# Causal attention on one core: scores of two heads side by side in 64-row halves of TensorE, with the rest of a group's work dealt over six slots

## The chip, the cores and the metric

The kernel runs on one core of one Trainium2 chip. The metric is the device time of one execution in microseconds (us). The engines are named as in the profile: PE (TensorE matmul), PEld (its weight loads), DVE (VectorE), ACT (ScalarE), POOL (GpSimd) and SP (SyncE, which here only issues DMAs). PSUM has eight banks of 128 x 512 fp32, and `PS[:, n, :]` is bank n.

## The reference, cut to what matters

Two layers on x of shape (8, 512, 256): causal attention with 16 heads of 16 and a gated MLP, a residual sum, then a long convolution and a mixture of experts. The change touches the attention alone:

```python
xn = _layernorm(x)
q, k, v = ...                      # einsum('btd,ed->bte', xn, w_qkv), 16 heads of 16
scores = jnp.einsum('bqhd,bkhd->bhqk', q, k) * SCALE
scores = scores + causal_bias      # -10000 above the diagonal
attn = jax.nn.softmax(scores, axis=-1)
out = jnp.einsum('bhqk,bkhd->bqhd', attn, v)
...
return jnp.einsum('btd,ed->bte', out, w_out)
```

## The kernel before, in words

The first part of the program treats the eight batch rows (b) in turn, called blocks here: the first block, a loop over six, and the last. The order of work on each engine is written out by hand in that engine's own function, and semaphores join them. Within a block PE does the rest of this block's MLP, the scores of the first heads between the query and key projections of the next block, then `attention` (L524), then the value projection of the next block, the output projection and again the MLP. Behind the eight blocks come the convolution and the experts, which the change does not touch.

**Precision.** q and k are split into a rounded part and a remainder (HI, LO). A score is hi·hi + hi·lo + lo·hi, done as one product over 48 rows: `qs` and `ks` hold three copies of 16 rows each, and `stack` on SP (L267) gathers them by DMA from `qk_parts` in DRAM. Rows 64 and 65 of `qs` carry minus the row maximum of each query in two parts, against ones in `ks`, so that the transposed product comes out with its maximum subtracted. `qs` and `ks` have 96 rows.

**Groups.** The 16 heads go in four groups (g) of four. For each group there are these steps:

1. Six score units (`unit`, L456): query tile 3 for heads 0 and 1, then for heads 2 and 3, the same for tile 2, then tile 1 for four heads and tile 0 for four heads. Every head has one product of q against the keys it can see (512, 384, 256 or 128 columns) and one product that adds the causal mask on the last 128 columns (L479, L480). Two pairs of banks take turns.
2. DVE takes the row maximum of each unit out of PSUM (`maxima`, L862), splits the 16 columns into two parts (L872), PE turns them into rows (`maxima_as_rows`, L483, four products), DVE copies the rows to `mrow` (L882), and SP sends them by two DMAs into rows 64 and 65 of `qs` (L297).
3. Transposed scores (`transposed_scores`, L492): one head at a time, four products into banks 4, 5 and 6 (the fill of those three banks). ACT takes the exponential of each bank into `PT` (`exps`, L679), POOL zeroes the upper triangles (`masks`, L1002).
4. Value products (`values`, L510): 16 products of a group in one piece, the four heads in four 32-column parts of PE, into bank 7, which ACT copies (`keep_heads`, L691).

In stage s of `attention`, PE does the score units of group s, the transposed scores of group s-1 and the value products of group s-2, in a fixed order. Stage 4 has no units; there the first products of the next block's MLP (`gate_up`, L385) stand between the heads. Stage 5 has only the value products of the last group. On SP, the row DMAs of group g come first and then `stack` of group g-1 for the next block, which waits until that group's transposed scores are done.

Of the kernel before, what the change touches and what calls it, by code (L numbers as in the profile page):

```python
# [15 lines left out]
P = 128  # L16
# [11 lines left out]
KS = 96  # L28
# [10 lines left out]
M0 = 64  # L39
# [13 lines left out]
def program(nc, x, wqkvT, woutT, wguT, wdT, wg1, bg1, wg2, bg2, winT, bin_, short, wo2, bo2, fw1, fb1, fw2, fb2,  # L53
# [16 lines left out]
    with ctx:  # L70
# [27 lines left out]
        ident16 = keep("ident16", [P, P], F16)  # L98
        mask16 = keep("mask16", [P, P], F16)
# [9 lines left out]
        zeros = keep("zeros", [P, T])  # L109
# [5 lines left out]
        qs = keep("qs", [KS, NH, T], F32R)  # L115
        ks = keep("ks", [KS, NH, T], F32R)
        V = keep("V", [P, NT, NH, 2 * HD])
        G = keep("G", [P, NT, C])
        Mneg = keep("Mneg", [P, 2, NT, GH])
        Mhi = keep("Mhi", [P, NT, GH], F32R)  # L120
        Mparts = keep("Mparts", [P, NT, 2, GH])
        mrow = keep("mrow", [2 * GH, T])
# [41 lines left out]
        w_in = sem("w_in"); w_ms = sem("w_ms"); w_zero = sem("w_zero"); w_hi = sem("w_hi"); w_done = sem("w_done")  # L164
        with nc.Block() as block:
# [13 lines left out]
            @block.gpsimd  # L179
            def _(pool):  # L180
                pool.memset(mask16[:, :], 0.0).then_inc(w_ms, 1)
                pool.memset(neghalf[:, :], -0.5)
                pool.memset(V[:, :, :, :], 1.0)
                pool.wait_ge(w_ms, 1)
                pool.affine_select(out=mask16[:, :], in_=mask16[:, :], compare_op=ALU.is_ge, fill=MASK, base=0,
                                   pattern=[[-1, P]], channel_multiplier=1).then_inc(w_ms, 1)
                pool.memset(f(ks[:, :, :]), 0.0).then_inc(w_zero, 1)
                pool.wait_ge(w_zero, 1)
                pool.memset(f(ks[M0:M0 + 2, :, :]), 1.0)

            @block.scalar
            def _(act):
                act.wait_ge(w_in, 16 * 9)
                for hi, src in ((Wqkv, st_qkv), (Wout, st_out), (Wg1, st_g1)):
                    act.activation(hi[:, HI, :, :], src[:, :, :], ACT.Copy).then_inc(w_hi, 1)
                act.activation(Wd[:, :, :], st_d[:, :, :], ACT.Copy)
                act.activation(ident16[:, :], ident[:, :], ACT.Copy).then_inc(w_done, 1)

            @block.vector
            def _(dve):  # L200
                dve.memset(zeros[:, :], 0.0)
                dve.memset(f(qs[:, :, :]), 0.0)
                dve.wait_ge(w_in, 16 * 9)
                for n, (w, src) in enumerate(((Wqkv, st_qkv), (Wout, st_out), (Wg1, st_g1))):
# [11 lines left out]
        UNITS = ((3, (0, 1), 512), (3, (2, 3), 512), (2, (0, 1), 384), (2, (2, 3), 384),  # L216
                 (1, (0, 1, 2, 3), 256), (0, (0, 1, 2, 3), 128))
# [3 lines left out]
        PIECES = (((0, 0, 0),), ((1, 0, 512), (3, 384, 896)), ((2, 0, 1024),))  # L221
        WIDTH = (512, 512, 256)
        COL = {0: 0, 1: 512, 2: 1024, 3: 896}

        def slot_of(g, u):

            if g == 0:
                return 2 if u % 2 == 0 else 4
            return 2 * (((NU + 1) * g + u + 1) % 2)

        def scores_of_unit(slot, u):

            qt, heads, keys = UNITS[u]
            if keys > 256:
                return [PS[:, slot + n, 0:keys] for n in range(2)], PS[:, slot:slot + 2, 0:keys]
            if keys == 256:
                both = PS[:, slot:slot + 2, :].rearrange("p a (b k) -> p (a b) k", b=2)
                return [PS[:, slot + n // 2, 256 * (n % 2):256 * (n % 2) + 256] for n in range(4)], both
            return ([PS[:, slot, 128 * n:128 * n + 128] for n in range(4)],
                    PS[:, slot, :].rearrange("p (a k) -> p a k", a=4))  # L240
# [5 lines left out]
        STACKED = 16 * 7  # L246
# [5 lines left out]
        with nc.Block() as block:  # L252
            @block.sync
            def _(sp):
# [12 lines left out]
                def stack(b, g):  # L267

                    at_least(sp, S["st_ps"], 48 * (b - 1) + 12 * (g + 1))
                    if g % 2 == 0:  # L270
                        sp.wait_ge(S["spilt"][g // 2], 32 * (b + 1))
                    sp.dma_start(f(qs[M0:M0 + 2, GH * g:GH * g + GH, :]),
                                 zeros[0:2, :].unsqueeze(1).to_broadcast([2, GH, T])).then_inc(S["stack_in"][g], 16)
                    for n, (dst, parts) in enumerate(((qs, Q_PARTS), (ks, K_PARTS))):
                        for blk, part in enumerate(parts):
                            sp.dma_start(
                                f(dst[HD * blk:HD * blk + HD, GH * g:GH * g + GH, :]),
                                qk_parts[n, g // 2, 64 * (g % 2):64 * (g % 2) + 64, part, :].rearrange(
                                    "(h d) t -> d h t", d=HD)).then_inc(S["stack_in"][g], 16)
# [17 lines left out]
                def rows_of_maxima(b, g):  # L297
                    sp.wait_ge(S["mrow_sb"], NG * b + g + 1)
                    for r in range(2):
                        sp.dma_start(f(qs[M0 + r:M0 + r + 1, GH * g:GH * g + GH, :]),  # L300
                                     mrow[GH * r:GH * r + GH, :]).then_inc(S["m_in"], 16)
# [39 lines left out]
            def _(pe):  # L341
# [114 lines left out]
                def unit(b, g, u):  # L456
# [9 lines left out]
                    elif g == 1 and u == 0:  # L466
                        pe.wait_ge(S["qk_lo"], 4 * up_to(b + 2))
                        pe.wait_ge(S["g_sb"], 2 * (b + 1))
                    elif u == 0:
                        pe.wait_ge(S["maxed"], NU * (NG * b + g))  # L470
                    elif u == 1:
                        pe.wait_ge(S["mrow_sb"], NG * b + g)
                    else:
                        pe.wait_ge(S["maxed"], NU * (NG * b + g) + u - 1)
                    qt, heads, keys = UNITS[u]
                    places, _ = scores_of_unit(slot, u)
                    for j, out in zip(heads, places):
                        hd = GH * g + j
# [1453 lines left out]
```

## Time and profile before

| | us |
|---|---|
| median of 3 runs (1380.56 to 1395.79) | 1385.74 |
| the profiled execution | 1385.04 |
| its span, first to last instruction | 1383.2 |
| PE busy in it | 1046.8 (76%) |
| DVE, ACT, POOL busy | 780.8, 495.4, 350.5 |
| transposes of xn for the next block, in block 5 and in the next (start) | 546.99 and 639.16 |

The six blocks of the loop are alike to some hundredths of a microsecond, and one of them (the one whose first group's maxima are turned at 560.38) is read as the sample. Busy time of an engine says little by itself: a group is read by when its maxima are turned into rows (L487), once a group, and by what PE did between two of them. The granted clock is a share of full speed: 1.00 is 2.4 GHz and 0.50 is 1.2 GHz.

### The profile page before, as it was taken

Reading aid. Unit: us, or ns where it says so; the run is one execution under the profiler, and the core shown is the slowest. Engines: PE = TensorE matmul, PEld = TensorE weight load, DVE = VectorE, ACT = ScalarE, POOL = GpSimd, SP = SyncE. Lnnn points to the kernel's source line nnn. Section 1 sums busy time; section 2 is a strip of 40 time slices with the busy share of each in tenths; the row PEclk is TensorE's granted clock in tenths of the full one; section 3 lists DMA queues with packets and bytes.
Section 4 is the critical chain, followed back from the end, with each engine's and each line's share of the span. In section 5 each row is a group of like instructions: output and inputs, shape, how many; then the busy total and the mean of one; then the engine's idle time right before and its main releaser. Section 6 shows DMA issues by size and latency. Waiting matters only on the chain. (4 is left out here: it accounts for less than half of the span.)

```text
span 1383.2 us, 21340 instructions
## 1 busy us (share of the span) xinstructions
PE 1046.8 (76%) x6548; PEld 808.4 (58%) x6549; DVE 780.8 (56%) x1506; ACT 495.4 (36%) x876; POOL 350.5 (25%) x601
## 2 busy tenths in 40 slices
PE   1769899999998999999989853699999818777000
PEld 1646776766766767667666541587888716555000
DVE  4255464664754646647545436388778745554345
ACT  1324445445344454453443512343334232222000
POOL 5102313213123132121231302023432310000774
PEclk9968979989989899899896865799999959999555
DMA  3923534536335345363341113233222144444454
GB/s 120 157 89 49 125 115 73 154 85 126 137 47 117 122 72 153 85 126 137 47 102 62 42 61 128 106 123 110 95 99 76 54 151 148 159 159 143 159 181 150
DMA packets 98007, 153.77 MB, mean 111 GB/s; under 512 B 9587, under 2 KB 73267, under 8 KB 95796
## 3 DMA queue, kind: packets, MB, share of 16 engines
q1 hardware_dynamic: 87604, 132.34, 35.6%
q0 software_dynamic: 6144, 16.79, 3.6%
q10 hardware_dynamic: 4224, 4.19, 0.9%
q8 instruction: 20, 0.33, 0.1%
q14 instruction: 15, 0.12, 0.0%
HBM read 84.08 MB, written 68.16 MB: 110 GB/s over the span
## 5 line engine op out<-in xcount | busy, mean ns | idle before, releaser
L869 DVE TENSOR_REDUCE Mneg<-PS 128x2 f32<-128x1024 f32 (+2 forms) x192 | 197.3, 1043 | 97.7 <-PE PS L480 95.9
L688 ACT ACTIVATE PT<-PS 128x512 f32<-128x512 f32 (+1 forms) x384 | 171.6, 535 | 194.0 <-PE PS L506 193.3
L479 PE MATMUL PS<-ks,qs 96*128 96x256 f32 (+3 forms) x512 | 175.2, 426 | 2.8 <-DVE xnT L798 1.5
L506 PE MATMUL PS<-qs,ks 96*128 96x512 f32 (+3 forms) x512 | 133.6, 381 | 13.0 <-DMA qs<-mrow 7.7
L1008 POOL TENSOR_TENSOR idle_p<-neghalf 128x1 f32<-128x1 f32 x128 | 24.9, 194 | 422.0 <-ACT PT L688 422.0
L480 PE MATMUL PS<-mask,ident 128*128 128x128 f16 x512 | 126.3, 253 | 0.0
L479 PEld LDWEIGHTS PS<-ks,qs 96*128 96x128 f32 x512 | 117.2, 231 | 14.3 <-issue 6.8
L506 PEld LDWEIGHTS PS<-qs,ks 96*128 96x128 f32 x512 | 98.1, 214 | 36.7 <-ACT PT L688 15.8
L348 PE MATMUL PS<-xnT,Wgu 128*128 128x512 f32 x384 | 96.9, 396 | 3.8 <-ACT V L633 2.4
L1014 POOL TENSOR_SCALAR_AFFINE_SELECT PT<-PT 128x256 f32<-128x256 f32 x256 | 98.4, 409 | 0.0
L519 PE MATMUL PS<-PT,V 128*32 128x512 f32 (+3 forms) x1024 | 81.2, 460 | 10.4 <-POOL PT L1014 10.4
L1725 PE MATMUL PS<-Wes,xbT 128*128 x504 | 84.0, 303 | 1.0 <-DVE yb L1764 0.6
L999 POOL TENSOR_TENSOR h<-h,h 128x512 fp32r<-128x512 f32 x40 | 51.1, 1286 | 128.8 <-ACT h L652 128.8
L480 PEld LDWEIGHTS PS<-mask,ident 128*128 128x128 f16 x512 | 55.3, 108 | 48.2 <-issue 27.2
L815 DVE SCALAR_TENSOR_TENSOR h<-PS,sil 128x512 f32<-128x512 f32 x48 | 32.4, 688 | 83.9 <-ACT sil L645 73.1
L348 PEld LDWEIGHTS PS<-xnT,Wgu 128*128 128x128 f32 x384 | 69.0, 188 | 18.2 <-ACT V L633 2.8
L1627 POOL DMA_INDIRECT slots_in<-xrows,posb x64 | 72.1, 1127 | 20.7 <-issue 20.7
L1711 PE MATMUL PS<-ident,xb 128*128 128x128 f32 x168 | 36.4, 302 | 51.9 <-PEq L1652 26.3
L1725 PEld LDWEIGHTS PS<-Wes,xbT 128*128 128x128 f32 x504 | 67.3, 193 | 11.2 <-issue 2.0
L1136 PE MATMUL PS<-v,Fwd 128*128 128x256 f32 x432 | 58.2, 298 | 17.5 <-DVE v L1286 15.1
L1815 POOL DMA_INDIRECT yg<-slots_out,posc x64 | 65.1, 1018 | 18.7 <-issue 18.3
L1742 ACT ACTIVATE xbT<-PS 128x256 fp32r<-128x256 f32 x84 | 32.3, 384 | 102.5 <-PE PS L1711 102.4
(208 smaller groups left out, 1840.7 us busy)
## 6 DMA issues: line engine op xcount, KB each, us to landing
qs<-qk_parts SPq DMA_DIRECT2D x96, 128.0 KB
ks<-qk_parts SPq DMA_DIRECT2D x96, 128.0 KB
slots_in<-zeros SPq DMA_DIRECT2D x8, 1344.0 KB, 8.1
xb<-slots_in SPq DMA_DIRECT2D x28, 384.0 KB, 3.3
slots_out<-yb SPq DMA_DIRECT2D x28, 384.0 KB, 2.5
qk_parts<-qhl SPq DMA_DIRECT2D x16, 512.0 KB, 2.6
qk_parts<-khl SPq DMA_DIRECT2D x16, 512.0 KB, 2.6
xn2T_parts<-xn2T SPq DMA_DIRECT2D x8, 1024.0 KB, 3.9
```

Of the source, the lines that this page charges most:

```text
L348: last = pe.matmul(out, lhs(i, c), rhs(j, c), start=last is None, stop=n == 0)
L479: pe.matmul(out, qs[:, hd, P * qt:P * qt + P], ks[:, hd, 0:keys], start=True, stop=False)
L480: last = pe.matmul(out[:, keys - P:keys], ident16[:, :], mask16[:, :], start=False, stop=True)
L506: last = pe.matmul(PS[:, 4 + n, col:col + T - P * kt], ks[:, hd, P * kt:P * kt + P], qs[:, hd, P * kt:T], start=True, stop=True)
L519: last = pe.matmul(PS[32 * j:32 * j + 32, 7, P * kt:T], V[:, kt, GH * g + j, :], PT[:, g % 2, j, COL[kt]:COL[kt] + T - P * kt], start=kt = ...
L688: act.activation(PT[:, g % 2, j, 512 * n:512 * n + width], PS[:, 4 + n, 0:width], ACT.Exp, scale=SCALE).then_inc(S["exped"], 1)
L869: dve.tensor_reduce(out=Mneg[:, 0, qt, heads[0]:heads[-1] + 1], in_=all_of, op=ALU.max, axis=AX.X, negate=True).then_inc(S["maxed"], 1)
L1014: last = pool.affine_select(out=blocks, in_=blocks, compare_op=ALU.is_ge, fill=0.0, base=0, pattern=[[0, 2], [1, P]], channel_multiplier=-1)
L1136: last = pe.matmul(PS[:, bank + 2 * half + q_ // 2, C * (q_ % 2):C * (q_ % 2) + C], Fwd[:, i, kc, P * q_:P * q_ + P], src[:, j, 2 * half + ...
L1627: pool.indirect_dma_start(slots_in, bass.IndirectOffsetOnAxis(posb[:, t, k:k + 1], axis=0), xrows[:, t, :], None).then_inc(U["sent"], 16)
L1725: ins = pe.matmul(PS[:, HALF + u % HALF, 0:C], xbT[:, u, a, c, :], Wes[:, z, c, bass.ds(expert * C, C)], start=n == 0, stop=n == 5)
L1815: pool.indirect_dma_start(yg[:, e, k, t, :], None, slots_out, bass.IndirectOffsetOnAxis(posc[:, e, t, k:k + 1], axis=0)).then_inc(X["got"] ...
```

## The change

Heads now go in pairs. `qs` and `ks` have 128 rows and eight places: head 2m lies in rows 0 to 63 and head 2m+1 in rows 64 to 127 of place m, each with 48 rows of parts and two rows for the maximum (`KP`, `KM`). Products of the two heads stand one behind the other, on different row halves and into different banks. Scores use 48 rows, transposed scores 50. The causal mask becomes, per half, two products of 64 rows with 64 (or 2 x 64) columns, 24 mask products a group where there were 16. The maxima are turned by one product of 32 columns instead of four of 8, into bank 0, and copied as 32 x 128 instead of 8 x 512. The transposed scores come in six steps a group, two heads in each, through banks 4, 5 and 6 in rotation, and lag two slots behind the units, so that the last two steps of a group fall into the next stage. The value products are cut into three pieces, in slots 3, 4 and 5.

```diff
-        UNITS = ((3, (0, 1), 512), (3, (2, 3), 512), (2, (0, 1), 384), (2, (2, 3), 384),
-                 (1, (0, 1, 2, 3), 256), (0, (0, 1, 2, 3), 128))
+        UNITS = ((3, (0,), 512), (3, (1,), 512), (2, (0,), 384), (2, (1,), 384),
+                 (1, (0, 1), 256), (0, (0, 1), 128))
...
+        LAG = 2
+        def fill_at(s, k):
+            return (s - 1, k - LAG) if k >= LAG else (s - 2, k - LAG + NU)
+        def bank_of(fill):
+            return 4 + fill % 3
...
                 def stack(b, g):
-                    sp.dma_start(f(qs[M0:M0 + 2, ...]), zeros...)
-                            sp.dma_start(f(dst[HD * blk:HD * blk + HD, GH * g:GH * g + GH, :]), ...)
+                            for half in range(2):
+                                sp.dma_start(f(dst[at:at + HD, 2 * g:2 * g + 2, :]), src[half])
...
                 def unit(b, g, u):
+                    for n, pr in enumerate(pairs):
+                        for half in range(2):
+                            at = rows_of(half, KP)
+                            pe.matmul(PS[:, slot + half, width * n:width * n + keys],
+                                      qs[at, 2 * g + pr, P * qt:P * qt + P], ks[at, 2 * g + pr, 0:keys], ...)
+                    for h_ in range(2):
+                        for half in range(2):
+                            at = rows_of(half, KH)
+                            last = pe.matmul(diagonal, maskT[h_][at, :], eye64[at, :]..., ...)
...
                 def transposed_scores(b, g, step):
+                    pair, n = 2 * g + step // 3, step % 3
+                    if step == 0:
                         pe.wait_ge(S["m_in"], 32 * (NG * b + g + 1))
+                    for half in range(2):
+                        fill = fill_of(pair, n, half)
+                        if fill >= 3:
+                            pe.wait_ge(S["exped"], 48 * b + fill - 2)
+                        for kt, col in FILLS[n]:
+                            last = pe.matmul(PS[:, bank_of(fill), col:col + T - P * kt], ks[...], qs[...], ...)
...
                 def attention(b, last):
                     for s in range(1, NG + 2):
+                        for k in range(NU):
+                            if s < NG and k != 1:
+                                unit(b, s, k)
+                            if k == 1 and 1 < s <= NG:
+                                maxima_as_rows(b, s - 1)
+                            g, step = fill_at(s, k)
+                            if 0 <= g < NG:
+                                transposed_scores(b, g, step)
+                            if s < NG and k == 1:
+                                unit(b, s, k)
+                            if s == NG and 2 <= k and not last:
+                                gate_up(b + 1, ((k - 2) // 2,), (k % 2,))
+                            if s >= 2 and k >= 3:
+                                values(b, s - 2, ((0,), (1,), (2, 3))[k - 3])
...
                 def parts_of_maxima(b, g):
-                    dve.tensor_copy(Mhi[:, :, :], Mneg[:, 0, :, :]).then_inc(S["mhi"], 1)
+                    dve.tensor_copy(Mparts[:, :, HI, :, :], Mneg[:, :, :, :]).then_inc(S["mhi"], 1)
-                    dve.tensor_copy(Mparts[:, :, HI, :], f(Mhi[:, :, :]))
...
                 def rows_of_maxima(b, g):
-                    dve.tensor_copy(mrow[:, :], PS[0:2 * GH, slot, :]).then_inc(S["mrow_sb"], 1)
+                    dve.tensor_copy(mrow[:, :], PS[0:2 * GH * NT, MT_BANK, 0:P]).then_inc(S["mrow_sb"], 1)
```

`unit` 1 of a group now waits for the copied rows of the group before, since both use bank 0. POOL's masks wait for the last step of their pair. The constants in the setup follow (two mask tiles, a 64-column identity, ones in rows 32 to 63 of each half of `ks`), and the zero DMA in `stack` and the zeroing of `qs` are gone.

## Rows read from the trace of the kernel before

**Rows 1.** Windows, a stage each: length, busy PE PEld DVE ACT POOL, PEclk, DMA.
```profile
560.38:573.82 13.44, 12.53 (x64) 9.75 (x64) 8.70 (x14) 6.50 (x14) 2.73 (x9) 0.75 0.17 70
573.82:587.05 13.23, 12.53 (x89) 8.03 (x88) 7.46 (x10) 6.25 (x15) 3.63 (x12) 0.86 0.45 62
587.05:598.84 11.79, 11.08 (x89) 7.40 (x89) 7.46 (x10) 5.84 (x14) 3.63 (x12) 1.00 0.49 70
598.84:613.10 14.26, 12.64 (x104) 7.82 (x104) 3.92 (x22) 8.33 (x17) 4.55 (x15) 1.00 0.57 87
```
**Rows 2.** Timeline of PE in the third stage: start, length, line, operation, [wait].
```profile
588.03 0.50 PE L479 MATMUL PS<-ks,qs 96*128 96x512 f32 x1
...
588.41 0.47 PE L479 MATMUL PS<-ks,qs 96*128 96x512 f32 x1
...
589.67 0.23 PE L480 MATMUL PS<-mask,ident 128*128 128x128 f16 x1
589.83 2.36 PE L519 MATMUL PS<-PT,V 128*32 128x512 f32 x32
...
594.31 0.34 PE L479 MATMUL PS<-ks,qs 96*128 96x384 f32 x1
...
594.83 0.36 PE L479 MATMUL PS<-ks,qs 96*128 96x256 f32 x1
...
595.82 0.88 PE L506 MATMUL PS<-qs,ks 96*128 96x512 f32 x4
596.53 0.22 PE L479 MATMUL PS<-ks,qs 96*128 96x128 f32 x1
...
597.20 0.94 PE L506 MATMUL PS<-qs,ks 96*128 96x512 f32 x4
598.84 1.04 PE L487 MATMUL PS<-ident,Mparts 128*8 128x128 f32 x8 [0.70 <-DVE Mparts L879]
```
**Rows 3.** Windows of 2 us around falls and returns of the clock (columns as in Rows 1).
```profile
564.00:566.00 2.00, 1.10 (x7) 0.96 (x7) 1.67 (x2) 0.57 (x2) 0.00 (x0) 1.00 0.01 4
...
568.00:570.00 2.00, 2.00 (x11) 1.62 (x10) 0.96 (x1) 0.05 (x1) 0.91 (x3) 0.50 0.00 0
...
576.00:578.00 2.00, 2.00 (x8) 1.03 (x7) 1.25 (x2) 0.00 (x0) 0.00 (x0) 0.64 0.01 4
...
738.00:740.00 2.00, 0.79 (x4) 0.51 (x5) 1.09 (x5) 0.00 (x0) 0.00 (x0) 0.50 0.00 0
...
764.00:766.00 2.00, 2.00 (x21) 1.19 (x13) 0.00 (x0) 0.35 (x1) 0.00 (x0) 0.70 0.00 0
```
**Rows 4.** Part 5 of the page: groups by line, busy us, mean ns | idle before.
```profile
L869 DVE TENSOR_REDUCE Mneg<-PS 128x2 f32<-128x1024 f32 (+2 forms) x192 | 197.3, 1043 | 97.7 <-PE PS L480 95.9
L688 ACT ACTIVATE PT<-PS 128x512 f32<-128x512 f32 (+1 forms) x384 | 171.6, 535 | 194.0 <-PE PS L506 193.3
...
L519 PE MATMUL PS<-PT,V 128*32 128x512 f32 (+3 forms) x1024 | 81.2, 460 | 10.4 <-POOL PT L1014 10.4
```
**Rows 5.** Timeline of the last block, from its fourth stage.
```profile
784.66 0.68 DVE L886 COPY mrow<-PS 8x512 f32<-8x512 f32 x1 [1.13 <-PE PS L487]
...
787.86 0.90 PE L506 MATMUL PS<-qs,ks 96*128 96x512 f32 x4 [0.55 <-DMA qs<-mrow]
...
794.38 0.19 POOL L1008 TENSOR_TENSOR idle_p<-neghalf 128x1 f32<-128x1 f32 x1 [0.57 <-ACT PT L688]
794.52 0.77 POOL L1014 TENSOR_SCALAR_AFFINE_SELECT PT<-PT 128x256 f32<-128x256 f32 x2
795.43 4.26 PE L519 MATMUL PS<-PT,V 128*32 128x512 f32 x32 [1.73 <-POOL PT L1014]
```
**Rows 6.** Timeline of SP and DVE: a stack's issues; the first block's next x.
```profile
512.06 1.36 SPq L276 DMA_DIRECT2D ks<-qk_parts  x3
...
56.81 0.43 SPq L257 DMA_DIRECT2D xin<-x  x1
...
72.61 1.40 DVE L765 BATCH_NORM_STATS2 stats<-xin 128x6 f32<-128x256 f32 x4 [11.34 <-DMA xin<-x]
```

More of the change, by code:

```diff
@@ L27 @@
 MASK = -10000.0 / SCALE
-KS = 96
+KH = 64
+KP = 48
+KM = 50
 HG = 64
@@ L214, in program, with rows_of, fill_of @@
         S = {n: sem("s_" + n) for n in names.split()}
[L216 to L217 removed]
+        UNITS = ((3, (0,), 512), (3, (1,), 512), (2, (0,), 384), (2, (1,), 384),
+                 (1, (0, 1), 256), (0, (0, 1), 128))
         NU = len(UNITS)
         BANK = (0, 2, 4, 6, 4, 6)
[L221 removed]
+        FILLS = (((0, 0),), ((1, 0), (3, 384)), ((2, 0),))
         WIDTH = (512, 512, 256)
         COL = {0: 0, 1: 512, 2: 1024, 3: 896}
+        MT_BANK = 0
         def slot_of(g, u):
[L227 to L240, printed above, removed]
+            if u % 2 == 0:
+                return 2
+            return 4 if g == 0 else 0
+        def rows_of(half, n):
+            return slice(KH * half, KH * half + n)
+        def fill_of(pair, n, half):
+            return 6 * pair + 2 * n + half
+        LAG = 2
[3 more added lines that the diff above has]
+            return 4 + fill % 3
         S["mhi"] = sem("s_mhi")
@@ L298, in rows_of_maxima @@
                     sp.wait_ge(S["mrow_sb"], NG * b + g + 1)
-                    for r in range(2):
-                        sp.dma_start(f(qs[M0 + r:M0 + r + 1, GH * g:GH * g + GH, :]),
-                                     mrow[GH * r:GH * r + GH, :]).then_inc(S["m_in"], 16)
+                    for half in range(2):
+                        at = KH * half + KP
+                        sp.dma_start(f(qs[at:at + 2, 2 * g:2 * g + 2, :]),
+                                     mrow[16 * half:16 * half + 16, :]).then_inc(S["m_in"], 16)
                 def clear_slots(b):
@@ new lines, in unit @@
+                    for h_ in range(2):
+                        for half in range(2):
+                            at = rows_of(half, KH)
+                            diagonal = PS[:, slot + half, :].rearrange("p (n k) -> p n k", n=len(pairs))[
+                                :, :, keys - P + KH * h_:keys - P + KH * h_ + KH]
+                            last = pe.matmul(diagonal, maskT[h_][at, :],
+                                             eye64[at, :].unsqueeze(1).to_broadcast([KH, len(pairs), KH]),
+                                             start=False, stop=h_ == 1, skip_group_check=True)
@@ L702, in attention @@
                     for s in range(1, NG + 2):
-                        if s == NG + 1 and not last:
-                            silu_of_gate(b + 1, 0)
-                            silu_of_gate(b + 1, 1)
-                        for j in range(GH):
-                            if s <= NG:
-                                exps(b, s - 1, j)
-                            if j == 1 and s >= 2:
-                                keep_heads(b, s - 2)
+                        for k in range(NU):
+                            g, step = fill_at(s, k)
+                            if 0 <= g < NG:
+                                exps(b, g, step)
+                            if k == 1 and s >= 3:
+                                keep_heads(b, s - 3)
+                    if not last:
+                        silu_of_gate(b + 1, 0)
+                        silu_of_gate(b + 1, 1)
+                    keep_heads(b, NG - 1)
                 def split_output(b):
```

181 lines of the change are left out of this document (85 added, 96 removed).

## The prediction

> **What bounds the kernel now.** I read the page first: PE 76% busy, DVE 56%, an average over unlike stages. The windows of one block's attention [rows 1] say more: from the turning of the first group's maxima to the end of the last value products it takes 13.44 + 13.23 + 11.79 + 14.26 = 52.7 us, eight times over, 422 of the 1383 us. In the third stage PE is busy 11.08 of 11.79 us, DVE 7.46 and ACT 5.84: PE sets a group's time. The timeline of PE [rows 2] splits it: a 512-column score with its mask takes 0.38 (588.03 to 588.41), two heads of 384 columns 0.52, four of 256 columns 0.99 (to 595.82), four of 128 columns 0.67, so the units take 4 x 0.38 + 2 x 0.52 + 0.99 + 0.67 = 4.2; a head's transposed scores 0.71, four 2.8; the values 2.36; the turning 1.04 and a wait of 0.70 for DVE. That is 11.1, the rest are small waits. Stages 1 and 2 hold the same or less work and take longer because the granted clock falls: 1.00 at 564 to 566, 0.50 at 568 to 570, back within 576 to 578 [rows 3], so 0.75 and 0.86 over the two stages [rows 1].
>
> **PE's work after the change.** No row shows two row halves at work together, so units and fills are bounded. Below: perfect overlap, 2.1 and 1.4. Above: none, 4.2 + 8 more mask products at half of a 0.17 pair (0.67 / 4) = 4.9, and 2.8. Nearest is the value row: four heads in four column parts of PE, 32 products of 0.46 mean [rows 4] in 2.36 [rows 2] where one behind the other they would take 14.7. So parts do run together, and I take 2.7 and 1.7, short of perfect because each head keeps its own weight loads. Values stay 2.36 but come in three pieces between products of another shape. The step from the last mask to the values (589.67 to 589.83) is 0.16, which bounds a change of shape from above (below nothing); four more changes are at most 0.64, I take 0.4. The Trainium skill, "TensorEngine Tiling (Array Packing)", Key Properties, says that a change of tiling mode drains the engine, which speaks against the change, and under Theoretical Speedup gives up to 2x for a contraction of 64 rows; by an exact 2x and no drain a group would be about 1 us shorter than my sum, and only the 0.16 bears on the drain here. One turning of 32 columns in place of four: 0.3, a quarter (bounds 0.26 and 1.04). PE's sum per group: 2.7 + 1.7 + 2.8 + 0.3 = 7.5 against 11.1.
>
> **The chain that then binds.** Turning, copy, DMA, first fill: 0.3; the copy has 128 columns instead of 512, 0.3 (bounds 0.17 and 0.68, row 784.66 [rows 5]); from the copy's end at 785.34 to the fill at 787.86 is 2.52, a DMA that PE waited for; with twice the pieces I take 2.6 (bounds 2.5 and 4). With hand-overs the first fill stands 3.4 behind its turning. Today two units and all value products lie in that time. Now PE has only the last fill of the group before, units 1 and 2: about 1.2, so about 1.9 us idle a group. Behind the first fill come five fills (1.4), units 3, 4, 5 and the next 0 (1.8) and the values (2.8): 6.0. A group is 3.4 + 6.0 = **9.4 us** at full clock. DVE has 197.3 / 32 = 6.2 of maxima [rows 4], some 0.8 of splitting and copying (one small copy fewer): 7.0, ACT 171.6 / 32 = 5.4 + 0.6: neither binds. The first stage has no values: PE 6.6 with the idle time, and DVE's chain sets it, 3.4 to the first fill and then three reductions, the splits and the waits between: 9.2.
>
> **The tail is longer.** Today the value products of group 2 and the first MLP piece fill the wait for the DMA in stage 4. Now nothing does: 3.4 idle but for one fill. Then six fills 1.7, MLP pieces (12.64 busy [rows 1] less 2 x 2.36, 4 x 0.71 and 1.04) 4.0, values 2.8: 11.9. Steps 4 and 5 of the last group come last, so both heads of a pair end together: exponentials 0.6, then POOL's masks for two heads one behind the other, each 0.19 + 0.77 and a hand-over [rows 5], 2.1, where today one is left. Then the values, 2.4: **17.0 against 14.26**.
>
> **Edits that I cost at nothing, or nearly.** The first turning of a block now waits until DVE has split the last key projection: +1.0 (one DVE pass of 1.04 [rows 4]) to -1.0 (shorter units before it); I take +0.3. `stack` issues 12 DMAs for 7, each 0.45 of SP (1.36 for three [rows 6]), 2 us more a group; the row DMAs of the next group queue behind them but come a group, 9 us, later; if that cover went, the first fill would come later one for one. In the first block the next x is loaded behind 48 issues instead of 28, so some 7 us after 56.81; its bytes landed only by 72.61 behind the same stack bytes [rows 6], so 0 (bounds 0 and 7, once). The setup's memsets lie beside the weight loads.
>
> **What the clock gives back.** This is where I choose. Before the fall in the sample PE was busy 1.10 of 2.00 us [rows 3]; after the change every group has such a gap, while stage 3 today has none and keeps 1.00 [rows 1]. So I expect a fall in each group. At half clock the values take 4.26 [rows 5] for 2.36, a factor 1.8. The 6.0 of work behind the first fill then costs between nothing and 6.0 x 0.85 = 5.1 more. I take 1.8, a third of it, because the value pieces and the fills stand close there and the clock has come back today while units and turnings ran (576 to 578 [rows 3]): 11.2 for groups 2 and 3. In the tail I take 1.5 of a possible 3.8 (values twice at 4.26), and 1.0 in the work behind it.
>
> **Sum.** Per block 0.3 + 9.2 + 11.2 + 11.2 + 18.5 + 1.0 = 51.4 against 52.7: -1.3, times 8 blocks -10. The profiled execution is 1385.04 (1.8 more than its span) and lies 0.7 below the median, so 1375.
>
> **The rivals.**
>
> *Forecast, chance 0.38: the halves overlap, the clock falls once a group and returns within it.* 1375, its own range 1345 to 1400 (groups 2 and 3 between 9.8 and 12.5).
>
> *Slower, 0.27: the clock stays down from the first group to the tail.* For it: in the last block it is 0.50 at 738 to 740 and comes back only within 764 to 766, though PE was busy throughout the units and fills between [rows 3]; and overlapped halves leave PE's streams still shorter between weight loads. Against it: the MLP pieces and values of the tail. Groups 2 and 3 become 9.4 + 5.1 = 14.5, the tail 17.0 + 4.0: 0.3 + 9.2 + 29.0 + 21.0 = 59.5, +6.8 a block, 1440. It decides from the point at which groups 2 and 3 take over (52.7 - 0.3 - 9.2 - 18.5 - 1.0) / 2 = 11.9 each. The Trainium skill, "TensorE: Matmul & The Clock Gate", HAM oscillation, tells the same of bursts parted by waits: each starts at the lower clock; the sample's fall agrees, and no run here yet has a wait in each group.
>
> *Faster, 0.22: the clock holds.* 0.3 + 9.2 + 9.4 + 9.4 + 17.0 = 45.3, -7.4 a block, 1326. For it: stage 4 has waits too and keeps 1.00 [rows 1]. Against it: the 1.9 of idle time in each group.
>
> *The halves don't run together, 0.13.* Units 4.9, fills 2.8: behind the first fill 2.4 + 3.5 + 2.8 = 8.7, a group 12.1, the first 10, the tail 18.1: 52.6, about 1385; but PE stays dense and the clock up (to 1440 if not).
>
> **The numbers.** About 1% is what a measurement here can tell from no change. Faster by over 1%: all of the third case, 0.16 of the forecast's, 0.03 of the last: 0.41. Slower: 0.25 of the second, 0.08 and 0.04: 0.37. The rest, 0.22, within. Both signs hold most of it; the range takes in the full-clock case to about its own bound of a group of 9 (1315) and the slower one with 10 us for its tail (1450).
>
> **What would show it.** Right: the windows from turning to turning at about 9, 11 and 11 us, a PE wait for the DMA of `mrow` ahead of the first fill in every group, PEclk at 0.5 and 1.0 within each; a tail of 17 us or more with PE waiting about 3 for POOL. Two score rows of a unit starting within 0.15 us in different halves show the overlap; 0.3 or more apart, none. PEclk at 1.00 through groups 2 and 3 makes it faster, at 0.50 throughout slower. Wrong in kind: a first fill that doesn't wait for the DMA, or DVE without idle time in a group.

## The result: slower by 2.8%

The changed kernel takes 1418.32 us, median of 10 runs (1414.02 to 1423.69), against 1383.51 (1369.57 to 1395.79) for the kernel before on the same chip: a ratio of 1.0283, interval 1.0246 to 1.032. The forecast was 1375 in a range of 1315 to 1450, so the time lies inside the range and on the other side of the forecast's sign, next to the rival "the clock stays down". The profiled execution is 1419.66 us, its span 1417.9, its mean granted clock 0.791 (0.868 before).

The windows of one middle block's attention, cut at the turnings of the maxima as in [rows 1] (length, busy time of PE, PEld, DVE, ACT, POOL, granted clock, DMA share, GB/s):
```profile
489.90:499.49 9.59, 8.13 (x71) 6.02 (x71) 7.62 (x12) 4.66 (x10) 1.78 (x6) 0.71 0.14 58
499.49:514.27 14.78, 13.88 (x91) 6.97 (x90) 6.64 (x9) 5.62 (x12) 3.55 (x12) 0.50 0.18 54
514.27:526.75 12.48, 11.59 (x86) 5.87 (x85) 6.64 (x9) 6.09 (x13) 3.55 (x12) 0.58 0.23 64
526.75:548.14 21.39, 16.22 (x105) 7.74 (x101) 3.79 (x22) 10.54 (x21) 5.32 (x18) 0.85 0.26 71
```
58.2 us against 52.7 (in the mean of the six middle blocks 59.1 against 53.1). The first stage won 3.9, the second lost 1.6, the third 0.7 (2.3 in two of the six, where it takes 14.08), the tail 7.1. The third column from the right is the reading that matters: 0.71, 0.50 and 0.58, where [rows 1] has 0.75, 0.86 and 1.00. The transposes of the next x stand at 73.83 for the first and 674.18 for the last time, at 77.27 and 639.16 before: the six block periods between, which hold the attention of the first six blocks, lose 38.5 us, the rest of the program wins 4.

Windows of 2 us of the same block (same columns), beside [rows 3]:
```profile
492.00:494.00 2.00, 0.76 (x10) 0.42 (x8) 2.00 (x3) 0.27 (x1) 0.00 (x0) 0.98 0.03 8
494.00:496.00 2.00, 1.79 (x16) 1.36 (x14) 1.95 (x3) 1.20 (x3) 0.00 (x0) 0.50 0.00 0
...
502.00:504.00 2.00, 1.31 (x10) 0.80 (x10) 1.66 (x2) 0.00 (x0) 0.91 (x4) 0.50 0.23 76
...
506.00:508.00 2.00, 2.00 (x14) 0.62 (x8) 0.00 (x0) 0.17 (x1) 0.00 (x0) 0.50 0.47 140
...
522.00:524.00 2.00, 2.00 (x21) 1.16 (x18) 0.86 (x1) 0.55 (x2) 0.08 (x1) 0.50 0.33 89
...
528.00:530.00 2.00, 0.00 (x0) 0.00 (x0) 1.75 (x17) 0.98 (x3) 1.70 (x6) 1.00 0.03 8
...
532.00:534.00 2.00, 2.00 (x7) 1.33 (x7) 0.00 (x0) 0.91 (x2) 0.00 (x0) 0.50 0.49 138
...
546.00:548.00 2.00, 2.00 (x24) 0.83 (x16) 0.43 (x1) 0.00 (x0) 0.00 (x0) 0.50 0.50 145
```
The clock falls behind a window in which PE was busy 0.76 of 2.00 and is still 0.50 at 522 to 524. Between, PE is busy nearly all the time but at each group's wait (1.31 of 2.00 at 502 to 504), and all of the time from 504 to 516. It falls twice more in the tail, behind PE's two long waits there. In the two blocks whose third stage takes 14.08 it does not come back before the tail; a window of one of them, whose last turning is at 428.47:
```profile
434.00:436.00 2.00, 2.00 (x8) 1.08 (x7) 0.00 (x0) 0.25 (x2) 0.00 (x0) 0.50 0.51 136
```
By windows of 0.5 us the first low stretch lasts 30 to 48 us in the six middle blocks of this kernel, and 10 to 14 in those of the kernel before. PE's timeline (start, length, line, operation, [wait]) names the waits:
```profile
489.90 0.38 PE L517 MATMUL PS<-ident,Mparts 128*32 128x128 f32 x2 [1.46 <-issue]
...
493.31 0.45 PE L498 MATMUL PS<-ks,qs 48*128 48x384 f32 x2 [1.24 <-DVE Mneg L913]
...
503.23 0.91 PE L537 MATMUL PS<-qs,ks 50*128 50x512 f32 x2 [0.69 <-DMA qs<-mrow]
...
530.26 0.61 PE L537 MATMUL PS<-qs,ks 50*128 50x512 f32 x2 [2.37 <-DMA qs<-mrow]
...
544.35 3.79 PE L552 MATMUL PS<-PT,V 128*32 128x512 f32 x32 [2.24 <-POOL PT L1055]
```
The first two, 1.46 ahead of the first turning and 1.24 for DVE's maxima, stand ahead of the first fall, the third is that of a group, the last two are those of the tail. Part 5 of the page (busy, mean ns, idle before), to be held against [rows 4]:
```profile
L552 PE MATMUL PS<-PT,V 128*32 128x512 f32 (+3 forms) x1024 | 129.0, 628 | 18.1 <-POOL PT L1055 18.1
```
The same 1024 value products take 129.0 us where they took 81.2: a mean of 628 ns for 460.

### The profile page after: what moved, and what is told of

It reads as the page before. It is cut to its first block and busy times, and to the rows that moved or that the text cites. A ratio compares the mean times of both kernels' runs of the same rounds, so it can differ in the third digit from the quotient of the medians.

```text
span 1417.9 us, 21637 instructions
## 1 busy us (share of the span) xinstructions
PE 1047.6 (74%) x6612; PEld 748.7 (53%) x6613; DVE 753.6 (53%) x1473; ACT 503.8 (36%) x875; POOL 343.0 (24%) x608
## 5 line engine op out<-in xcount | busy, mean ns | idle before, releaser
L726 ACT ACTIVATE PT<-PS 128x512 f32<-128x512 f32 (+1 forms) x384 | 178.6, 525 | 219.2 <-PE PS L537 217.8
L537 PE MATMUL PS<-qs,ks 50*128 50x512 f32 (+3 forms) x512 | 146.7, 524 | 36.4 <-DMA qs<-mrow 30.4
L552 PE MATMUL PS<-PT,V 128*32 128x512 f32 (+3 forms) x1024 | 129.0, 628 | 18.1 <-POOL PT L1055 18.1
L498 PE MATMUL PS<-ks,qs 48*128 48x256 f32 (+3 forms) x512 | 127.1, 507 | 15.8 <-DVE Mneg L913 12.5
L537 PEld LDWEIGHTS PS<-qs,ks 50*128 50x128 f32 x512 | 87.1, 277 | 76.2 <-issue 52.2
L498 PEld LDWEIGHTS PS<-ks,qs 48*128 48x128 f32 x512 | 69.2, 262 | 87.0 <-DVE Mneg L913 42.0
L371 PE MATMUL PS<-xnT,Wgu 128*128 128x512 f32 x384 | 110.9, 436 | 3.8 <-ACT V L669 2.4
L371 PEld LDWEIGHTS PS<-xnT,Wgu 128*128 128x128 f32 x384 | 75.0, 205 | 25.0 <-issue 5.6
L506 PE MATMUL PS<-eye,maskT 64*128 64x64 f16 (+1 forms) x768 | 71.5, 252 | 0.0
L1856 POOL DMA_INDIRECT yg<-slots_out,posc x64 | 65.7, 1026 | 18.4 <-issue 18.0
L1177 PEld LDWEIGHTS PS<-v,Fwd 128*128 128x128 f32 x432 | 57.2, 205 | 18.5 <-DVE v L1327 15.9
```

What stands on the lines that cost most here:

```text
L371: last = pe.matmul(out, lhs(i, c), rhs(j, c), start=last is None, stop=n == 0)
L498: pe.matmul(PS[:, slot + half, width * n:width * n + keys], qs[at, 2 * g + pr, P * qt:P * qt + P], ks[at, 2 * g + pr, 0:keys], start=n == ...
L506: last = pe.matmul(diagonal, maskT[h_][at, :], eye64[at, :].unsqueeze(1).to_broadcast([KH, len(pairs), KH]), start=False, stop=h_ == 1, sk ...
L537: last = pe.matmul(PS[:, bank_of(fill), col:col + T - P * kt], ks[at, pair, P * kt:P * kt + P], qs[at, pair, P * kt:T], start=True, stop=True)
L552: last = pe.matmul(PS[32 * j:32 * j + 32, 7, P * kt:T], V[:, kt, GH * g + j, :], PT[:, g % 2, j, COL[kt]:COL[kt] + T - P * kt], start=kt = ...
L726: act.activation(PT[:, g % 2, 2 * m + half, 512 * n:512 * n + width], PS[:, bank_of(fill), 0:width], ACT.Exp, scale=SCALE).then_inc(S["exp ...
```

## The experiments

The theory: the change takes work away from TensorE, the chain from turning to first fill stays as long as it was, so PE gets a wait in every group and two in the tail, and the clock falls at them. Rivals: the new products and changes of shape are too much work (B), or the chain bounds the stages by itself (C). Lengths of the four stages in one middle block, from windows or turnings of each profile, and the mean of their sum over the six middle blocks, since the blocks of one kernel differ (those of the kernel before least: 52.8 each, but 54.3 in the first of the six):

| kernel | stage 1 | stage 2 | stage 3 | tail | mean sum | median us | ratio to before |
|---|---|---|---|---|---|---|---|
| before | 13.44 | 13.23 | 11.79 | 14.26 | 53.1 | | 1 |
| changed | 9.59 | 14.78 | 12.48 | 21.39 | 59.1 | 1418.32 | 1.0283 |
| e1 tail filled | 9.82 | 12.83 | 13.54 | 15.83 | 52.4 | 1368.46 | 0.9930 |
| e2 groups filled | 8.83 | 10.59 | 9.67 | 22.26 | 50.8 | 1357.48 | 0.9849 |
| e3 both | 8.83 | 10.60 | 9.68 | 14.60 | 43.7 | 1298.47 | 0.9433 |
| f3 before, one wait filled | 11.23 | 11.78 | 11.78 | 14.38 | 49.2 | 1348.57 | 0.9764 |
| g3 real work only | 9.93 | 9.55 | 11.16 | 17.2 | 46.9 | 1322.47 | 0.9623 |

**e1: the tail's waits filled with work that is there anyway.**
```diff
-if s == NG and 2 <= k and not last:
-    gate_up(b + 1, ((k - 2) // 2,), (k % 2,))
+if s == NG and k == 1 and not last:
+    gate_up(b + 1, (0,))
+if s == NG + 1 and k == 1 and not last:
+    gate_up(b + 1, (1,))
```


> Edit: in the block's last two steps the four hidden-layer pieces of the next block (L371 on xnT, Wgu; 1.2 us each at full clock) leave the places between the fills: two go behind the last turning, where TensorE waits 2.37 us for the mrow transfer (530.26), two behind the last fill, where it waits 2.24 us for POOL's masks (544.35). No work is added or removed. Theory A (the loss is TensorE's clock plus uncovered waits in the tail): both waits fill and the two half-clock stretches of the tail (531.7 to 535.3 and 545 to 549) go: 4.6 to 6 us a block in seven blocks, 1418 falls to 1376 to 1386. Rival B (extra products and shape changes: the pieces' sum is the bound, not the waits): the pieces take as long wherever they stand: 1410 to 1418. Rival C (the chain of transfer, exponentials and masks bounds the tail by itself): the waits shrink but the fills run no earlier, 1400 to 1410.

1368.46 us, ratio 0.9930 (0.9901 to 0.9959), a larger gain than the 1376 to 1386 expected. PE's timeline in the tail:
```profile
498.74 3.55 PE L371 MATMUL PS<-xnT,Wgu 128*128 128x512 f32 x8
502.21 0.74 PE L537 MATMUL PS<-qs,ks 50*128 50x512 f32 x4
...
508.64 2.11 PE L371 MATMUL PS<-xnT,Wgu 128*128 128x512 f32 x8
510.96 2.36 PE L552 MATMUL PS<-PT,V 128*32 128x512 f32 x32 [0.21 <-POOL PT L1056]
```
The first fill no longer waits, the wait for POOL is 0.21 for 2.24, and the values behind it take 2.36 for 3.79. The tail is 5.6 us shorter in this block and 6.2 in the mean of the six; with the other stages a block wins 6.7, and seven of that are 47 of the 49 us that 3.5% (1.0283 less 0.9930) are. The same work in another place: B falls for the tail, and C expected 1400 or more.

**e2: unneeded products in the waits of the first three stages.** `spare(bank, n)` issues n products of a mask tile with the ones, 128 rows by 256 columns, into a bank that is free then.
```diff
+pe.matmul(PS[:, bank, 0:256], maskT[0][:, :],
+          ones16[:, :].unsqueeze(1).to_broadcast([P, 2, P]), start=True, stop=True, ...)
...
+spare(6, 12)             # ahead of the first turning
+spare(6, 11 or 2)        # s == 1, k == 2 or 3, ahead of the unit
+spare(5, 4)              # s > 1, k == 1, ahead of the turning
+spare(1, 5)              # s > 1, k == 1, ahead of the unit
+spare(4, 9)              # s > 1, k == 2, ahead of the unit and the first fill
```


> Edit: 61 products a block that no one needs (128 rows by 256 columns fp16, some 0.107 us each at full clock) are put where TensorE waits in the first three stages: 12 ahead of the first turning, 11 and 2 ahead of the third and fourth unit of the second group, and in groups three and four 4 ahead of the turning, 5 behind it, 9 ahead of the first fill. Their results are overwritten. 6.5 us of work are added per block at full clock, 13 at half. Theory A (the loss is the clock): the clock stays at 1.00 through the stages, they fall from 9.6, 14.8 and 12.5 to 14.1 us to 9.3 to 10.5 each, 6 to 9 us a block: 1350 to 1375, although work is added. Rival B (the work or the order is too much for TensorE): every product adds its time where TensorE is busy: 1440 to 1520. Rival C (the chain of maxima, turning, transfer and fill bounds a stage): the products fit into waits and move nothing: 1410 to 1425.

1357.48 us, ratio 0.9849 (0.9786 to 0.9913): 61 products more in every block, and 4% faster than the changed kernel. This is the run that tells the theories apart; B expected 1440 or more, C 1410 or more.

**e3: both.** The two diffs together.

> Edit: both the moved hidden-layer pieces in the tail and the 61 products in the stages. Theory A: both gains add, 10 to 14 us a block: 1310 to 1340, faster than the kernel before. Rival B: 1435 to 1515. Rival C: 1395 to 1415.

1298.47 us, ratio 0.9433 (0.9365 to 0.9501): the fastest kernel of the study (h2 is level with it), faster than both parts alone and than the 1310 to 1340 expected. The windows of its four stages:
```profile
427.83:436.66 8.83, 8.74 (x87) 6.04 (x88) 7.39 (x12) 5.07 (x12) 1.79 (x6) 1.00 0.16 63
436.66:447.26 10.60, 10.36 (x109) 5.74 (x108) 6.79 (x9) 5.48 (x13) 3.57 (x12) 1.00 0.28 76
447.26:456.94 9.68, 9.43 (x100) 5.21 (x99) 6.79 (x9) 5.61 (x13) 3.57 (x12) 1.00 0.29 83
456.94:471.54 14.60, 13.26 (x104) 6.96 (x101) 3.78 (x22) 10.44 (x21) 5.35 (x18) 1.00 0.33 91
```
1.00 in all four. The sum is 43.7, 14.5 less than in the changed kernel; over eight blocks that is 116 us, and from 1.0283 to 0.9433 is 8.3% of 1418, 117. So the clock and the waits together, which this run does not part, carry the whole loss and more.

**e4: the tail's waits filled with unneeded products instead.**
```diff
+if s == NG and k == 1:
+    spare(1, 20)
+if s == NG + 1 and k == 1:
+    pe.wait_ge(S["exped"], 48 * b + 46)
+    spare(4, 18)
```


> Edit: the hidden-layer pieces stay where the change has them; 20 of the same unneeded products go behind the last turning's fill (the wait of 2.37 us for the mrow transfer) and 18 behind the last fill (the wait of 2.24 us for POOL). The waits themselves stay as long. Theory A: only the clock changes: the half-clock stretches 531.7 to 535.3 and 545 to 549 go, and the value products fall from 3.79 us to about 2.8: 2 to 3.5 us a block in eight blocks, 1390 to 1402. Rival B: 38 products add up to 4 us a block where they overlap work, 1418 to 1450. Rival C: 1415 to 1420.

1390.48 us, ratio 1.0114 (1.0078 to 1.0149): 1.7% gained by 38 products a block that do nothing.
```profile
513.96 3.83 PE L481 MATMUL PS<-ones,maskT 128*128 128x256 f16 x20
517.72 0.50 PE L543 MATMUL PS<-qs,ks 50*128 50x512 f32 x2
...
530.21 2.36 PE L558 MATMUL PS<-PT,V 128*32 128x512 f32 x32
```
The last values take 2.36 us. The first wait did not stay as long as it was: the 20 products run at 0.50 and put the first fill 5.0 us behind its turning (512.70), where it was 3.5. From there to the end of the values this tail takes 14.9 at a clock of 1.00, the changed kernel's 17.9. So the clock costs that tail 3.0 us, about half of the 6.2 that e1 won there; the rest is the wait itself, used. The total can't be split like this: of the 3.1 us that a middle block wins in e4, half lies in stages 2 and 3, which the edit leaves alone, and where the clock now comes back after 17 us in all six blocks. Why it does so is not shown.

**f1 and f2: the filling of e2 in two parts.**
```diff
 # f1: only spare(6, 12), spare(6, 11), spare(6, 2)
 # f2: only spare(5, 4), spare(1, 5), spare(4, 9) in stages 2 and 3
```


> Edit: of the 61 unneeded products a block only the 25 of the first stage stay (12 ahead of the first turning, 11 and 2 ahead of the third and fourth unit of group two); groups three and four and the tail are as the change has them. Theory A1 (one fall in the first stage, after which the clock stays down until long dense work: without it the whole loss goes): as with all 61, 1350 to 1370. Theory A2 (each group's own wait makes a fall): stage one keeps 1.00, the clock falls at the wait of the second stage, one stage later: half the gain or less, 1385 to 1410. Rival B (added work costs): 1418 to 1440.

> Edit: only the 36 products of groups three and four stay (4, 5 and 9 each); the first stage has its waits back, so the clock falls there. Theory A1: it stays at 0.50 through both groups, where each product now takes twice its time: 14.8 and 12.5 to 14.1 us become 16 to 18: 1435 to 1470. Theory A2: dense products bring the clock back in the second stage, which then takes 11 to 13 us and the third 9.7: 1375 to 1400. Rival B: 1440 or more.

f1: 1414.79 us, ratio 1.0228 (1.0193 to 1.0263), a gain of half a percent, with intervals that overlap, and less than the 1385 to 1410 of A2. f2: 1392.62 us, ratio 1.0110 (1.003 to 1.0191), inside A2's range. Windows of f1, at the first wait of stage 2 and of stage 3:
```profile
492.00:494.00 2.00, 0.98 (x8) 0.66 (x10) 2.00 (x3) 0.00 (x0) 1.20 (x4) 0.59 0.15 45
...
506.00:508.00 2.00, 1.18 (x9) 0.79 (x10) 1.76 (x2) 0.05 (x1) 1.14 (x4) 0.51 0.29 78
```
Stage 1 kept 1.00, and then each stage fell at its own waits, of 0.56 for DVE and 0.8 for the DMA (in two of the six middle blocks the clock stayed down from the first of these falls into the tail). In f2 the clock is down from stage 1 and comes back in stage 2, among the dense products:
```profile
492.00:494.00 2.00, 2.00 (x15) 1.16 (x15) 0.95 (x2) 0.00 (x0) 1.29 (x5) 0.50 0.19 49
494.00:496.00 2.00, 2.00 (x18) 1.38 (x16) 1.27 (x3) 0.34 (x1) 0.00 (x0) 0.87 0.51 152
496.00:498.00 2.00, 1.88 (x16) 0.72 (x14) 0.88 (x1) 1.72 (x4) 0.00 (x0) 1.00 0.45 135
```
So it goes, 13.5 to 14 us behind the fall, in five of the six middle blocks. In the sixth, with the same products, it stays down through stage 2 (17.79 us) and is back only in stage 3:
```profile
402.00:404.00 2.00, 2.00 (x22) 0.85 (x20) 0.48 (x3) 1.04 (x2) 0.00 (x0) 0.50 0.00 0
```
Theory A1, by which the whole loss goes with the first fall, is out: every wait has to be filled, or the next one undoes what the first filling won. That a fall can last over two stages is not out.

**f3: the kernel before, with 9 such products in its one wait.**
```diff
+if s == 1 and u == 1:
+    at_least(pe, S["hg_sb"], b)
+    spare(6, 9)
 if s <= NG and u in (1, 2, 4, 5):
```


> Edit to the kernel before the change: 9 such products ahead of the first transposed scores of a block, where TensorE waits 0.91 us for the mrow transfer (564.90) and behind which the granted clock falls. Theory A: stages one and two fall from 13.44 and 13.23 to about 12 and 11.8, some 2.5 to 3 us a block: 1357 to 1366, well above the 1298 of the change with both fillings, so that the change itself is a gain of 4 to 5% once the clock holds in both. Rival D (any kernel of this kind gains the same from filled waits, and the change is a loss by itself): about 1310 to 1330. Rival B: 1383 to 1400.

1348.57 us, ratio 0.9764 (0.9709 to 0.9819), a larger gain than the 1357 to 1366 expected and a smaller one than D's; stages 1 and 2 went from 13.44 and 13.23 to 11.23 and 11.78. So the kernel before was paying for the same thing; with the nine products its clock doesn't fall in any middle block, though it still waits 0.70 us for DVE ahead of its turnings. Against it the change with both fillings is 0.9433 / 0.9764, 3.4% faster. With its groups alone filled (e2, 0.9849) it is not: its tail takes that much.

**f4: the same 61 products in the wrong place.**
```diff
+if s < NG and k == 4:
+    spare(5, 25 if s == 1 else 18)
```


> Edit: the same 61 products a block, but not where TensorE waits: 25, 18 and 18 stand ahead of the fifth unit of groups two, three and four, among products that run without a gap. Theory A (what counts is the wait that they fill): the clock falls at the same waits; 61 products at 0.11 to 0.21 us add 6 to 13 us a block less what the denser work brings back: 1425 to 1500. Rival E (what counts is the amount of full-array work, wherever it stands): 1350 to 1385.

1449.90 us, ratio 1.0476 (1.044 to 1.0511), 1.9% slower than the change. The falls are where the waits are, one a group:
```profile
506.00:508.00 2.00, 0.99 (x11) 0.55 (x9) 1.93 (x5) 0.27 (x1) 0.00 (x0) 0.54 0.24 92
...
520.00:522.00 2.00, 1.30 (x10) 0.83 (x10) 1.70 (x2) 0.00 (x0) 0.75 (x3) 0.50 0.24 73
...
536.00:538.00 2.00, 1.88 (x19) 0.78 (x16) 0.96 (x1) 2.00 (x4) 0.00 (x0) 0.72 0.48 137
```
Its mean clock is 0.839, above the changed kernel's 0.791, and it is slower: a mean clock is no measure of the time. E falls.

**g1, g3: real work in the waits.** The value products of groups one and two move one stage later, behind the turning, where PE waits for the row transfer.
```diff
-if s >= 2 and k >= 3:
+if k == 1 and s in (3, NG):
+    values(b, s - 3, range(NT))
+if s == NG and k in (1, 2) and not last:
+    gate_up(b + 1, (0,), (k - 1,))
+if s == NG + 1 and k == 1 and not last:
+    gate_up(b + 1, (1,))
+if s >= NG and k >= 3:
     values(b, s - 2, ((0,), (1,), (2, 3))[k - 3])
```
g3 is this alone; g1 has 43 unneeded products beside it (stages 1 and 2).

> Edit: both fillings, but groups three and four's unneeded products are cut from 36 to 18 (the second stage alone), and real work fills the later waits: the value products of groups one and two move one stage later, in one piece each, behind the second unit of stage three and the last turning of stage four, where TensorE waits for the mrow transfer; the hidden-layer pieces as in the first filling. Theory A2 (a filled wait holds the clock, whatever fills it): no stage has a fall; the second stage loses its value products (about 9 us instead of 10.6), the third and the tail stay: 1275 to 1300. Rival F (full-array products hold the clock, 32-column value products don't): stage three and the tail fall to half: 1310 to 1345.

> Edit: no unneeded products at all; the value products one stage later and the hidden-layer pieces in the tail's waits. Theory A2: the clock falls at the waits of stages one and two, which have nothing to fill them, and comes back at the value products of stage three; stages of about 9.6, 12 to 14 and 10 to 12 and a tail of 15: 1325 to 1355. Theory A1 (after the first fall it stays down to the tail): 1360 to 1385.

g3: 1322.47 us, ratio 0.9623 (0.9554 to 0.9691), a little under its range: a kernel with no wasted work that beats both. Its clock stays down for 24 us in every middle block and comes back at the moved value products, so part of this gain is the waits, used:
```profile
462.00:464.00 2.00, 2.00 (x16) 0.88 (x19) 2.00 (x3) 0.86 (x3) 1.33 (x5) 0.50 0.02 4
...
466.00:468.00 2.00, 2.00 (x35) 1.12 (x27) 0.40 (x1) 0.68 (x2) 0.00 (x0) 0.85 0.55 145
```
g1: 1319.72 us, ratio 0.9574 (0.9504 to 0.9644), a miss: 1275 to 1300 was expected. g1's windows at the end of stage 2:
```profile
536.00:538.00 2.00, 1.82 (x24) 1.44 (x22) 1.34 (x2) 1.98 (x5) 0.00 (x0) 1.00 0.58 138
538.00:540.00 2.00, 2.00 (x21) 1.26 (x18) 1.93 (x4) 1.72 (x5) 1.56 (x6) 0.83 0.57 142
540.00:542.00 2.00, 1.80 (x9) 0.76 (x7) 1.18 (x3) 1.60 (x4) 0.27 (x2) 0.50 0.18 54
```
No wait stands ahead of the fall, PE is busy nearly throughout, and the clock falls all the same, in each of the six middle blocks. What is missing there is the value products, which I had moved away: units and fills alone are left.

**h1, h2: that stretch filled as well.** 15 unneeded products among the units and fills of g1's stage 2; in h2 12 more in stage 3.
```diff
+if (s, k) in LATE:       # h1: 5 each at s == 2, k == 3, 4, 5; h2: 4 each at s == 3 too
+    spare({3: 6, 4: 5, 5: 4}[k], LATE[s, k])
```


> Edit to the kernel with late value products and 18 unneeded products in the second stage: 15 more of them, 5 each ahead of the fourth, fifth and sixth unit of the second stage, where TensorE has no wait of its own but only overlapped score units and fills, and where the trace shows the granted clock fall from 1.00 to 0.50 (538 to 540). Theory A3 (a stretch of overlapped units and fills alone brings the clock down like a wait does, and any denser product between them holds it): the second stage keeps 1.00 and the value products of group one take 2.36 us instead of 4.26: 1285 to 1305. Rival F (the value products themselves lower it, so the fall only moves): 1312 to 1325. Rival B (15 products cost 1.6 to 3 us a block): 1330 or more.

> Edit: as the kernel beside it and 12 more such products, 4 each at the same three places of the third stage. Theory A3: the clock now holds into the tail as well: 1275 to 1295. Rival F: 1310 to 1325. Rival B: 1335 or more.

h1: 1309.51 us, ratio 0.9459 (0.9378 to 0.9540), between the two ranges; h2: 1306.13 us, ratio 0.9428 (0.9342 to 0.9513), level with e3 and above its 1275 to 1295. The windows of h1:
```profile
538.00:540.00 2.00, 1.93 (x24) 1.32 (x21) 1.88 (x3) 1.23 (x4) 1.70 (x6) 1.00 0.45 131
...
550.00:552.00 2.00, 2.00 (x16) 0.48 (x12) 1.68 (x19) 0.60 (x2) 1.59 (x6) 0.53 0.02 5
```
The fall at the end of stage 2 is gone and the value products behind it take 2.36 us, not 4.26: F falls, and A3 is borne out: the denser products held the clock there, in five of the six middle blocks. The gain is smaller than A3 put it: stage 3 wins 2.5 us, the 15 products cost stage 2 1.0, and the fall at the start of the tail, which g1 has too, stays. h2 removes that too (1.00 to the end of the tail) for 3 us more, inside the spread of the runs.

**g2: half the unneeded products of e3.** 6, 6 and 1; 2, 2 and 5.

> Edit: the tail's filling as before and half the unneeded products (6, 6, 1 in stage one; 2, 2, 5 in groups three and four), so that about half of each wait stays open. Theory A2 with a shorter wait too short to bring the clock down: 1285 to 1300, the same or a few us less than with all. Theory A2 with half a wait still enough for a fall in some stages: 1305 to 1350.

1340.20 us, ratio 0.9727 (0.9660 to 0.9794). In one block of its profile the value pieces take 1.06, 0.85 and 0.86 us, in the next 1.93, 1.24 and 0.86: half a wait is enough for a fall in three of the six middle blocks.

**g4: the value products in one piece, nothing else.**
```diff
-if s >= 2 and k >= 3:
-    values(b, s - 2, ((0,), (1,), (2, 3))[k - 3])
+if s >= 2 and k == 3:
+    values(b, s - 2, range(NT))
```


> Edit: one part of the change undone alone: the value products of a group in one piece at the fourth step instead of three pieces between units and fills. Rival B (changes of shape and the pieces cost): 0.4 us of four shape changes fewer in three groups and a denser block that brings the clock back earlier: 1390 to 1405. Theory A2 (the waits, not the pieces): the waits stay, the fall stays: 1410 to 1430.

1424.12 us, ratio 1.0345 (1.0275 to 1.0416). Fewer changes of shape bring nothing; B falls here too.

## Why the prediction was wrong

**PE's work in a group: right in sum.** At full clock, from e3's timeline (a row's time is the distance to the next start):
```profile
431.23 0.44 PE L504 MATMUL PS<-ks,qs 48*128 48x384 f32 x2
...
431.58 0.48 PE L543 MATMUL PS<-qs,ks 50*128 50x512 f32 x2
...
436.66 0.41 PE L523 MATMUL PS<-ident,Mparts 128*32 128x128 f32 x2
...
440.20 0.50 PE L543 MATMUL PS<-qs,ks 50*128 50x512 f32 x2
...
441.81 1.07 PE L558 MATMUL PS<-PT,V 128*32 128x512 f32 x8
442.81 0.50 PE L504 MATMUL PS<-ks,qs 48*128 48x256 f32 x4
...
443.25 0.36 PE L543 MATMUL PS<-qs,ks 50*128 50x256 f32 x2
443.55 0.85 PE L558 MATMUL PS<-PT,V 128*32 128x384 f32 x8
444.33 0.44 PE L504 MATMUL PS<-ks,qs 48*128 48x128 f32 x4
...
444.71 0.47 PE L543 MATMUL PS<-qs,ks 50*128 50x512 f32 x2
445.11 0.86 PE L558 MATMUL PS<-PT,V 128*32 128x256 f32 x16
445.90 0.50 PE L504 MATMUL PS<-ks,qs 48*128 48x512 f32 x2
...
446.31 0.48 PE L543 MATMUL PS<-qs,ks 50*128 50x384 f32 x4
446.72 0.61 PE L481 MATMUL PS<-ones,maskT 128*128 128x256 f16 x4
```
A unit of 512 columns takes 0.41, of 384 0.35, of 256 0.44, of 128 0.38, so six take 2.3 (2.7 taken); a pair's three fills 0.40 + 0.41 + 0.30, a group's 2.2 (1.7); the value pieces 1.00 + 0.78 + 0.79, 2.6 (2.8); the turning 0.3. Together 7.4 for 7.5. The halves do run together: the two products of 512 columns take 0.50 from the first start to the last end (445.90), as one did before (588.03 [rows 2]), and with the masks 0.41 where one head took 0.38. The fills gain less, 1.11 a pair for the 0.71 of one head. The value pieces exceed the 2.36 of one block by 0.2; what changes of shape cost in the fills is not parted. The Trainium skill, "TensorEngine Tiling (Array Packing)", Key Properties, says that a change of tiling mode drains the engine; g4, which has fewer of them, gained nothing (1424.12 us).

**The chain: right.** From turning to first fill 3.54 in e3 (436.66 to 440.20), 3.74 in the changed kernel, 3.4 forecast. The first stage came at 9.59 (9.8 in the mean) for 9.2, and the tail's two waits are those named: 2.37 for the DMA and 2.24 for POOL (2.1).

**The edits costed at nothing: near enough.** The first block's next x comes 3.4 us earlier (73.83 for 77.27), where 0 was taken. From x's transposes to the first turning a block needs 0.4 more (0.3 taken). The 1.0 taken for the work behind the tail isn't there: from the tail's end to the next first turning it is 0.5 more in all.

**The tail's sum: too short.** The 17.0 at full clock is about 18.4, an estimate from 3.5 up to the first fill in the changed kernel and 14.9 behind it in e4. Six fills with a wait for ACT among them take 3.2 there for 1.7, the MLP pieces 4.5 for 4.0, the wait for POOL a little less than taken.

**What the clock gives back: wrong, and this is the step that failed.** I took 1.8 of a possible 5.1 us for groups 2 and 3, 11.2 each, "because the value pieces and the fills stand close there and the clock has come back today while units and turnings ran". Measured are 14.78 and 12.3 to 14.1 (13.0 in the mean), 5.4 us a block more for the two. The full 5.1 (4.8 by the factor of 1.8 that it came from) gives 14.5: stage 2 is the rival's number, and stage 3 lies between. In the tail I took 18.5 (1.5 of 3.8); it is 21.39, near the rival's 21.0, with 3.0 for the clock and 1.4 for the sum above. That [rows 3] had the clock back within 576 to 578 came from the old products, a head at a time over 96 rows; I carried it over to overlapped halves. Nor was stage 3 without a gap, as I read it: 0.70 stands ahead of its turning [rows 2], and the clock held. In the changed kernel the clock stays down 30 to 48 us, though value pieces stand among them. Units and fills alone kept it at 0.50 in g3, and in g1 it fell among them without a wait; 15 products over 128 rows held it there in h1. What sets how long it stays down is open: the first three stages are the same in the changed kernel, in e1 and in e4, and the low stretch lasts 30 to 48, 17 to 41 and 17 us. The rival's own argument named the change ("overlapped halves leave PE's streams still shorter"), and I gave it 0.27.

**Why 1418 and not the rival's 1440.** It put 6.8 us on each of eight blocks. The attention of the six middle blocks loses 6.0 each, and 0.5 more stands between blocks; the first block loses 3.9, but the last, 60.5 us long before, wins 3.9, and the first starts 2.4 earlier.

**"The clock holds" was worth nearly what it said,** in part by luck: 45.3 us a block there, 43.7 in e3, with 9.4 for a group against 10.60 and 9.68 with the fillings in them, and a tail of 17.0 against 14.60. But that tail is e1's; with the 18.4 of above e3's block would be 47.5. And the clock doesn't hold by itself.

The Trainium skill, "TensorE: Matmul & The Clock Gate", HAM oscillation, tells of a kernel whose bursts, parted by waits of some 3 to 5 us for DMA, each start at the lower clock. f1 and f4 agree in kind, with a fall at each group's waits, but the waits here are of 1.5 us and less (1.01 and 0.70 in stages 1 and 2 of f4).

## What to carry to other kernels

When an edit takes work from TensorE but not from the chain that feeds it, count the granted clock as part of the edit: put other work into each wait that opens, real work first, and check the granted clock stage by stage afterwards. Fill all of them: each one left open brought its own fall (f1), and half filled ones did so in three of six blocks (g2). Read more than one block: the low stretches differ from block to block of one kernel. And try the cheap filling on the old kernel too before the new one is judged: here it was worth 2.4% there.

## What the runs showed of the hardware

- The granted clock stayed at 0.50 (1.2 GHz) from 494 to 524 us, and from 504 to 516 PE was recorded busy all of the time: the page's busy share doesn't say that the clock will rise. With products over all 128 rows between the others it was back after some 14 us in five of six blocks (f2: 0.50, 0.87, 1.00), and in the sixth after 34.
- Such products are nearly free in a wait: nine take 1.09 us at full clock (439.11 to 440.20 in e3), and 61 a block made the kernel 4% faster (e2 against the change).
- Score products of two heads in the two row halves run together almost perfectly, 0.41 us with masks for both against 0.38 for one before; cut into three fills a pair, the transposed scores do so less (1.11 for 0.71).
- What exactly makes the clock fall in a stretch of overlapped products, and how long it then stays down, is not settled; the runs show where it fell and what kept it up, no more.
